# A graph, attention and mixture-of-experts layer: experts on chosen rows instead of all, 128-partition edge loads, and 119 of 391 edge columns placed by one-hot products

## The chip, the cores and the metric

The kernel runs on one core of a Trainium2 chip. The metric is the time of one execution in microseconds; the median of three runs before the change is 1317.04 us (1315.56 to 1323.51). All times below come from the profile of one execution of the kernel before.

## What is computed

There are 3125 tokens of 256 values and 50,000 edges with weights.

```python
xn = _layernorm(x, axis=-1)
x = x + _L0_gnn_ref(xn, src, dst, edge_weight, L0_gnn_weight) + _L0_mix_ref(xn[None], ...)[0]
x = x + _L0_ffn_ref(_layernorm(x, axis=-1)[None], ...)[0]

# gnn: segment sum over edges, then relu(support @ weight)
gathered = edge_val[:, None] * x[edge_col]
support = jax.ops.segment_sum(gathered, edge_row, num_segments=N_NODES)

# ffn: 8 experts of 256 -> 512 -> 256, the best two of each token, weighted by a softmax
top_vals, top_idx = jax.lax.top_k(logits, K)            # K = 2
w = jax.nn.softmax(top_vals, axis=-1)
w_full = jnp.einsum('bsk,bske->bse', w, jax.nn.one_hot(top_idx, E, dtype=w.dtype))
for e in range(E):
    h = jax.nn.gelu(jnp.einsum('bsd,dh->bsh', xn, W1[e]) + b1[e], approximate=False)
    y_e = jnp.einsum('bsh,hd->bsd', h, W2[e]) + b2[e]
    y = y + y_e * w_full[..., e, None]
```

The mix part is linear attention with 8 heads. Of the eight experts of a token only two have a weight that isn't zero.

## The kernel before

The tokens form 25 tiles of 125. The edges of a tile are gathered into C = 17 blocks of 128, so there are NB = 425 blocks, each with 128 slots.

**Stage 0, the edges.** SyncE loads source, destination and weight of the edges as tables of 128 partitions by J = 391 columns: 127 partitions in one DMA (line 390) and the rest on the last partition in another (line 391). VectorE works out tile, rank and slot of each edge (lines 916 to 953). Each edge is a record of four numbers that must go to its slot.

**Scattering and placing.** Of the 391 columns of records, CH x 17 = 323 are scattered to the table `slots` in HBM, one indirect DMA of GpSimd per column (line 491), beside the stages 1 and 2. The last JP = 68 are put into their slots by one-hot products behind stage 2 (`place`): VectorE and ScalarE build two one-hot patterns and fields per column, TensorE multiplies them into four banks (line 797). The sums go to HBM (`placed`) and are added to the scattered records later. The semaphore `stage2_done` (line 1131) waits for all scatters and for the placing.

**Stages 1 and 2** are layer norm, projections and attention, over tiles. They write `table` (the rows that edges gather) and `mixed`. Beside them the experts' weights are loaded and split into a high and a low float32r half, since each expert product is made of three float32r products (`three`, lines 811 to 813).

**Last stage.** Work goes by pairs of tiles, in a loop over pairs, each engine with its own order of the same steps. GpSimd gathers the 128 rows of a block by an indirect DMA (line 516) into one of 17 buffers; it waits for `block_added` until the sum 17 blocks back is done. ScalarE and VectorE scale the rows and split them into halves (lines 669, 1162), TensorE sums them by a one-hot matrix (lines 825, 826). After 34 blocks the pair's result x2 is normed, turned and multiplied by Wr; the route gives each token a weight per expert (`gate`). Then TensorE computes all eight experts for all 250 tokens of the pair: for each expert 24 products of 250 columns (`hidden`) and 24 of 256 (`output`), while the blocks of the next pair are summed between them. VectorE adds each expert's result times `gate` to y. The last pair is a single tile.

The sequencer of an engine hands its instructions over in order, so what stands behind a wait stands too.

Of the kernel before, what the change touches and what calls it, by code (L numbers as in the profile page):

```python
# [23 lines left out]
P = 128  # L24
# [5 lines left out]
LAST = E - (P - 1) * J  # L30
# [3 lines left out]
CH = 19  # L34
# [9 lines left out]
W2T = 2 * T  # L44
PAIRS = NT // 2
SUM_EXPERTS = 6
PART = -(-2 * C // SUM_EXPERTS)
NORM_FROM = 4
HIGH = PART
EPS = 1e-5  # L50
RSQRT_BITS = 0x5F3759DF
assert NT % 2 == 1 and NT * T == N
# [63 lines left out]
def build(nc, x, src, dst, edge_weight, w_gnn, wq, bq, wk, bk, wv, bv, wo, bo, gamma, beta, Wr, br,  # L116
          W1, b1, W2, b2, out):
    ctx = ExitStack()
    with ctx:
# [8 lines left out]
        placed = nc.dram_tensor("placed", (P, NB, 4), F32, kind="Internal").ap()  # L128
# [3 lines left out]
        extra = nc.dram_tensor("extra", (N, D), F32, kind="Internal").ap()  # L132

# [5 lines left out]
        ones = sb("ones", [P, 1])  # L139


        with ExitStack() as early:
# [35 lines left out]
        with ExitStack() as mid:  # L178
            q_t = sb("q_t", [P, KD, N], F32, mid)
            wq_s, wk_s, wv_s, wo_s, wg_s = (sb(n, [P, KD, D], F32, mid)  # L180
                                            for n in ("wq_s", "wk_s", "wv_s", "wo_s", "wg_s"))
# [23 lines left out]
            stage = sb("stage", [P, 2, NE // 4 * D * 2], F32, mid)  # L205

        with ExitStack() as late:
            iota_a = sb("iota_a", [P, WAYS * P], F32, late)
# [5 lines left out]
            sums = sb("sums", [P, NQ, WAYS, 4], F32, late)  # L214

        with ExitStack() as between:
            over_acc = sb("over_acc", [P, NT, D], F32, between)
# [4 lines left out]
        rows = sb("rows", [P, C, D], F32R)  # L222
        rows_h = sb("rows_h", [P, HIGH, D], F32R)
        onehot = sb("onehot", [P, 2, PART, T], F32R)
        slot_rec = sb("slot_rec", [P, 2, C, 4])
        slot_more = sb("slot_more", [P, 2, C, 4])
        slot_col = sb("slot_col", [P, 2, C], I32)
        mixed_in = sb("mixed_in", [P, 2, D])
        extra_in = sb("extra_in", [P, 2, D])
        x2 = sb("x2", [P, 2, D])  # L230
        z = sb("z", [P, 2, D])
# [3 lines left out]
        xf_h = sb("xf_h", [P, KD, W2T], F32R)  # L235
        xf_l = sb("xf_l", [P, KD, W2T], F32R)
        h = sb("h", [P, HC, W2T])
        h_h = sb("h_h", [P, 2, HC, W2T], F32R)
        h_l = sb("h_l", [P, 2, HC, W2T], F32R)
# [4 lines left out]
        share = sb("share", [P, 2, 4])  # L244
        gate = sb("gate", [P, 2, NE])
        gate_t = sb("gate_t", [NE, 2, T])
        y = sb("y", [P, 2, D])

        hp = ctx.enter_context(nc.psum_tensor("hp", [P, 2, HC, 256], F32))
        yp = ctx.enter_context(nc.psum_tensor("yp", [P, 2, 2, D], F32))  # L250
        agg = ctx.enter_context(nc.psum_tensor("agg", [P, 2, D], F32))
        misc = ctx.enter_context(nc.psum_tensor("misc", [P, 512], F32))
        banks = hp[:, :, :, :].rearrange("p a (b c) n -> p (a b) (c n)", b=2)

        q_p = [b[:, 0:W2T].rearrange("p (c n) -> p c n", c=KD) for b in (banks[:, 0, :], misc[:, :])]
        kv_now = [banks[:, 1, :], agg[:, :, :].rearrange("p a n -> p (a n)")]
        k_p, v_p = [b[:, 0:D] for b in kv_now], [b[:, D:2 * D] for b in kv_now]
        g_p = banks[:, 2, 0:D]
        mix_p = banks[:, 2, 0:D]
        xn_tp = banks[:, 3, 0:W2T].rearrange("p (c n) -> p c n", c=KD)  # L260
        over_p = misc[0:1, 0:1]
        before_p = banks[:, 3, 0:NT]
        NK = P + HEADS // KD
        attn_p = [banks[:, b, 0:KD * NK].rearrange("p (c n) -> p c n", c=KD) for b in range(2)]
        kv_p = [yp[:, c, :, :].rearrange("p a n -> p (a n)")[:, 0:P + 1] for c in range(KD)]

        place_p = [yp[:, 0, :, :].rearrange("p a n -> p (a n)"), yp[:, 1, :, :].rearrange("p a n -> p (a n)"),
                   agg[:, :, :].rearrange("p a n -> p (a n)"), misc[:, :]]
# [21 lines left out]
        slots_in = [sem(f"slots_in{i}") for i in range(2)]  # L290
        rest_in = [sem(f"rest_in{i}") for i in range(2)]
        row_in = [sem(f"row_in{c}") for c in range(C)]
        onehot_set, block_added, x2_set, normed, turned, xf_high, xf_low = map(sem, (
            "onehot_set", "block_added", "x2_set", "normed", "turned", "xf_high",
            "xf_low"))
        (logits_mm, diff_set, tanh_set, gate_set, gate_turned, gate_copied, bias_mm, y_begun,
         hidden_mm, h_set, h_high, h_split, expert_mm, y_added, y_stored) = map(sem, (
# [1037 lines left out]
```

## Time and profile before

| | |
|---|---|
| median of three runs | 1317.04 us |
| profiled execution, its span | 1310.7 us |
| TensorE matmul busy | 985.6 us (75%) |
| VectorE busy | 877.2 us (67%) |
| ScalarE busy | 622.6 us (48%) |
| GpSimd busy | 778.7 us (59%) |
| stage2_done, start of the last stage | 524.4 us |

The table of busy time by stage has, for each window, PE, PEld, DVE, ACT and POOL in this order, each with its number of instructions. In the profile's rows PE is TensorE, PEld its weight loads, DVE VectorE, ACT ScalarE, POOL GpSimd and SP SyncE; a q behind it is the engine's sequencer. "issue" is idle time that no semaphore explains. Two views matter here: the busy time by stage, which tells who works in which part, and the chain of waits, which tells who was waited for. A register load (TENSOR_LOAD) reads one number from memory into a register of an engine's sequencer.

### The profile page before, as it was taken

How to read it: one execution, taken by the hardware profiler on the slowest of the kernel's cores; microseconds unless marked ns; L12 is line 12 of the kernel's file. 1: busy time of each engine (PE TensorE's matmuls, PEld its weight loads, DVE VectorE, ACT ScalarE, POOL GpSimd, SP SyncE). 2: the span in 40 equal slices, each digit the busy share in tenths (PEclk: the TensorE clock that was granted, in tenths of full speed). 3: DMA queues.
4: the chain of work that ended last, by engine and by line, in shares of the span. 5: the costliest groups of instructions: out<-in, count | busy, mean ns of one | idle time of the engine just before them, and what ended most of it. 6: DMA issues, size and time to landing. Idle time of an engine off the chain costs nothing.

```text
span 1310.7 us, 25747 instructions
## 1 busy us (share of the span) xinstructions
PE 985.6 (75%) x7197; PEld 918.4 (70%) x7197; DVE 877.2 (67%) x2357; ACT 622.6 (48%) x1562; POOL 778.7 (59%) x757
## 2 busy tenths in 40 slices
PE   0002878876779000349999999999999999999998
PEld 0001666654578000239999999999999999999998
DVE  0997555556689000357778787877878788787652
ACT  0001343434379000236576566756657575665644
POOL 0057777777788777667565656556565555656000
PEclk9999999988789555559999999999999999999999
DMA  4200111136510010333333333233332323333000
GB/s 112 100 2 13 49 46 44 41 109 198 144 26 3 3 30 2 101 104 103 104 91 99 107 86 102 78 98 90 98 111 82 98 81 98 90 97 102 20 10 4
DMA packets 77953, 97.60 MB, mean 74 GB/s; under 512 B 33229, under 2 KB 61512, under 8 KB 77916
## 3 DMA queue, kind: packets, MB, share of 16 engines
q0 software_dynamic: 30736, 56.41, 15.8%
q10 hardware_dynamic: 26296, 23.20, 6.3%
q1 hardware_dynamic: 20884, 17.55, 4.4%
q8 instruction: 17, 0.28, 0.1%
q14 instruction: 20, 0.16, 0.0%
HBM read 81.24 MB, written 15.20 MB: 74 GB/s over the span
## 4 chain that ended last, share of the span: by engine, by line
PE 52%; POOL 26%; issue 10%; DVE 4%; DMA 3%; ACT 2%; SPq 1%; POOLq 1%; ACTq 0%; DVEq 0%
POOL slots L491 24%; PE yp L811 7%; PE yp L813 7%; PE yp L812 7%; PE hp L812 7%; PE hp L811 7%; PE hp L813 7%; PE agg L825 3%; PE agg L826 3%; POOL rows L516 2%; DVE seen L931 2%; ACT h L679 1%; DMA weight<-in_edge_weight 1%; PE misc L883 1%; SPq L391 1%
## 5 line engine op out<-in xcount | busy, mean ns | idle before, releaser
L516 POOL DMA_INDIRECT rows<-table,slot_col x425 | 430.3, 1013 | 261.6 <-issue 143.8
L491 POOL DMA_INDIRECT slots<-rec_buf x323 | 347.1, 1075 | 173.7 <-issue 173.4
L679 ACT ACTIVATE h<-hp,b_s 128x250 f32<-128x250 f32 (+1 forms) x416 | 167.3, 454 | 236.0 <-PE hp L813 236.0
L669 ACT ACTIVATE rows_h<-rows,slot_rec 128x256 fp32r<-128x256 f32 x425 | 180.4, 496 | 135.0 <-DMA rows<-table,slot_col 133.3
L813 PE MATMUL hp<-xf_h,w1l 128*128 128x250 f32 (+1 forms) x832 | 233.9, 281 | 0.0
L812 PE MATMUL hp<-xf_l,w1h 128*128 128x250 f32 (+1 forms) x832 | 233.4, 281 | 0.0
L811 PE MATMUL hp<-xf_h,w1h 128*128 128x250 f32 (+1 forms) x832 | 233.0, 280 | 0.0
L811 PE MATMUL yp<-w2h,h_h 128*125 128x256 f32 x800 | 226.6, 283 | 0.0
L812 PE MATMUL yp<-w2l,h_h 128*125 128x256 f32 x800 | 224.7, 281 | 0.0
L813 PE MATMUL yp<-w2h,h_l 128*125 128x256 f32 x800 | 224.7, 281 | 0.0
L825 PE MATMUL agg<-rows_h,onehot 128*125 128x256 f32 x425 | 119.5, 312 | 125.4 <-DVE rows L1162 125.3
L1244 DVE TENSOR_TENSOR h_l<-h,h_h 128x500 fp32r<-128x500 f32 (+1 forms) x208 | 134.1, 659 | 93.9 <-ACT h_h L685 88.5
L1162 DVE SCALAR_TENSOR_TENSOR rows<-rows,slot_rec,rows_h 128x256 fp32r<-128x256 f32 x425 | 176.9, 477 | 24.6 <-ACT rows_h L669 24.3
L825 PEld LDWEIGHTS agg<-rows_h,onehot 128*125 128x125 f32 x425 | 82.6, 194 | 137.0 <-issue 108.9
L812 PEld LDWEIGHTS hp<-xf_l,w1h 128*128 128x128 f32 x832 | 159.1, 191 | 0.0
L811 PEld LDWEIGHTS hp<-xf_h,w1h 128*128 128x128 f32 x832 | 158.8, 191 | 0.0
L813 PEld LDWEIGHTS hp<-xf_h,w1l 128*128 128x128 f32 x832 | 158.2, 190 | 0.0
L811 PEld LDWEIGHTS yp<-w2h,h_h 128*125 128x125 f32 x800 | 148.6, 186 | 4.3 <-issue 4.3
L812 PEld LDWEIGHTS yp<-w2l,h_h 128*125 128x125 f32 x800 | 148.6, 186 | 0.0
L813 PEld LDWEIGHTS yp<-w2h,h_l 128*125 128x125 f32 x800 | 148.6, 186 | 0.0
L685 ACT ACTIVATE h_h<-h 128x500 fp32r<-128x500 f32 (+1 forms) x208 | 126.1, 606 | 7.9
L826 PE MATMUL agg<-rows,onehot 128*125 128x256 f32 x425 | 111.1, 291 | 0.0
(177 smaller groups left out, 1521.5 us busy)
## 6 DMA issues: line engine op xcount, KB each, us to landing
stage<-in_L_ffn_W ACTq DMA_DIRECT2D x16, 512.0 KB, 5.2
rows<-table,slot_col POOLq DMA_INDIRECT x425, 2.8
x_in<-in_x ACTq DMA_DIRECT2D x50, 125.0 KB
slots<-rec_buf POOLq DMA_INDIRECT x323
extra<-zeros SPq DMA_DIRECT2D x4, 781.2 KB
table<-g_out ACTq DMA_DIRECT2D x25, 125.0 KB
mixed<-k_map ACTq DMA_DIRECT2D x25, 125.0 KB
mixed_in<-mixed SPq DMA_DIRECT2D x25, 125.0 KB
```

What stands on the lines that cost most here:

```text
L491: pool.indirect_dma_start(slots, bass.IndirectOffsetOnAxis(ap=rec_buf[:, b, c, 3:4].bitcast(I32), axis=0), rec_buf[:, b, c, :], None, boun ...
L516: pool.indirect_dma_start(rows[:, c, :].bitcast(F32), None, table, bass.IndirectOffsetOnAxis(ap=slot_col[:, b, c:c + 1], axis=0))\
L669: act.activation(rows_h[:, q % HIGH, :], rows[:, c, :].bitcast(F32), ACT.Copy, scale=slot_rec[:, b, c, 1:2]).then_inc(rows_high, 1)
L679: act.activation(h[:, c, 0:n], hp[:, e % 2, c, 0:n], ACT.Gelu, bias=b1_s[:, e, c:c + 1]).then_inc(h_set, 1)
L685: act.activation(h_h[:, e % 2, c - 1:c + 1, 0:n], h[:, c - 1:c + 1, 0:n], ACT.Copy).then_inc(h_high, 1)
L811: pe.matmul(o, lh, rh, start=start, stop=False)
L812: pe.matmul(o, lh, rl, start=False, stop=False)
L813: return pe.matmul(o, ll, rh, start=False, stop=stop)
L825: pe.matmul(agg[0:T, b, :], onehot[:, e % 2, i, :], rows_h[:, q % HIGH, :], start=c == 0, stop=False)
L826: pe.matmul(agg[0:T, b, :], onehot[:, e % 2, i, :], rows[:, c, :], start=False, stop=c == C - 1).then_inc(block_added, 1)
L1162: dve.scalar_tensor_tensor(rows[:, c, :], rows[:, c, :].bitcast(F32), slot_rec[:, b, c, 1:2], rows_h[:, (first + blocks.index((b, c))) % H ...
L1244: dve.tensor_tensor(h_l[:, e % 2, r, 0:n], h[:, r, 0:n], h_h[:, e % 2, r, 0:n].bitcast(F32), ALU.subtract).then_inc(h_split, 1)
```

## The change

**Edge loads.** The first 390 columns come as 128 partitions, the last 80 edges as one number on each of 80 partitions. The biases b1 and b2 come as rows of 8 partitions, not as single numbers spread over 128 partitions.

**Placing.** CH is 16 instead of 19: 272 columns are scattered, 119 are placed. The sums stay in SBUF (`sums_kept` reserves their room), `scattered` is loaded from `slots` in one DMA, and all 425 blocks' records are added up at once.

**Last stage.** There is no loop over pairs. `stages()` gives one list of steps, sorted by a position that counts blocks; each engine takes its own part of each step in that order. A gathered row goes to its sum as it is, in float32, in a ring of 12 buffers; the weight is in the one-hot matrix, which VectorE makes by two operations for each 6 blocks ("hot"). After a pair: x2 is stored to `out`, normed (`norm`), turned, multiplied by Wr (`logits`); ranks of the tokens in their experts' lists come from products with triangular matrices (`rank`). GpSimd writes each token's normed row, its weight and its number into its two experts' lists in HBM (`send`, 4 indirect DMAs a pair). A list of up to 56 blocks of 128 rows, each of one expert, is built from the counts (`start`, `table`): as many as are sure to be full are worked on after each pair (0, 0, 4, 8, ... 36, 39), and the other 17 after the last. For each block: SyncE reads its address into a register and loads it (`fetch`), TensorE turns it, multiplies by W1 of its expert (a register gives the expert), ScalarE applies gelu, TensorE turns the result and multiplies by W2, and GpSimd adds the 128 rows to `out` by an accumulating indirect DMA (`give`), which waits for the one before. Behind the last pair SyncE first fills up the ends of the eight lists, one register load and one DMA for each.

```diff
-LAST = E - (P - 1) * J
+FULL = E // P
+LAST = E - P * FULL
...
-CH = 19
+CH = 16
...
+        for d, name in ((0, "x2"), (1, "norm"), (6, "turn"), (8, "logits"), (12, "rank"), (14, "start"), (16, "table"), (19, "send"), (21, "landed")):
+            at.append((end + d, 1, name, p, 0))
+        lo, hi = full_slots(p - 1), full_slots(p)
+        pos = max(end + 27, pos)
...
-                sp.dma_start(t[0:P - 1, :], v[0:(P - 1) * J].rearrange("(p j) -> p j", p=P - 1)).then_inc(edges_in, 16)
-                sp.dma_start(t[P - 1:P, 0:LAST], v[(P - 1) * J:E].rearrange("(p j) -> p j", p=1)).then_inc(edges_in, 16)
+                sp.dma_start(t[:, 0:FULL], v[0:P * FULL].rearrange("(p j) -> p j", p=P)).then_inc(edges_in, 16)
...
+                    for e in range(NE):
+                        r = sp.value_load(end_at[0:1, e:e + 1], min_val=0, max_val=(NE - 1) * ROOM + N)
+                        sp.dma_start(routed[bass.ds(r, P), :], fill[:, e, :]).then_inc(fill_out, 16)
...
+                    if x_ >= RING:
+                        pool.wait_ge(block_added, x_ - RING + 1)
...
+                if name == "give":
+                    k = p
+                    pool.wait_ge(y_set, k + 1)
...
+                    if k:
+                        pool.wait_ge(y_added, 16 * k)
...
-                act.dma_start(b1_s[:, :, :], b1.rearrange("e (c p) -> p e c", p=P)).then_inc(small_in, 16)
...
+                act.dma_start(bias_in[r:r + NE, 0:HID], b1).then_inc(small_in, 16)
...
+                    pe.wait_ge(row_in[x_ % RING], 16 * (x_ // RING + 1))
+                    pe.matmul(agg[0:T, b, :], onehot[:, (p * parts_of(0) + part) % 2, q % PART, :], rows[:, x_ % RING, :],
+                              start=c == 0, stop=c == C - 1).then_inc(block_added, 1)
...
+                    e = pe.value_load(slot_e[0:1, k:k + 1], min_val=0, max_val=NE - 1)
+                    pe.wait_ge(x_low, k + 1)
...
+                    s(dve.tensor_tensor(now, iota_row[:, :].unsqueeze(1).to_broadcast([P, hi - lo, T]),
+                                        slot_row[:, lo:hi].unsqueeze(2).to_broadcast([P, hi - lo, T]), ALU.is_equal))
+                    dve.tensor_tensor(now, now, slot_w[:, lo:hi].unsqueeze(2).to_broadcast([P, hi - lo, T]), ALU.mult).then_inc(onehot_set, 1)
```

How the order on GpSimd changes in the last stage. Before, the list holds gathers alone (`rows<-table`); here is its end, from the last gather of the loop over pairs to the last tile.

```order
L516 DMA rows<-table,slot_col 128x256 [waits block_added]
L523 REGISTER_ALU
L523 COMPARE_AND_BRANCH
L516 DMA rows<-table,slot_col 128x256 [waits slots_set,block_added]
L516 DMA rows<-table,slot_col 128x256 [waits block_added] x16
L119 UNCONDITIONAL_BRANCH
```

After, for one pair in the middle: gathers, the four sends (`routed<-z`) and the gives (`out<-y`) in one list.

```order
L659 DMA rows<-table,slot_col 128x256 [waits block_added] x16
L678 DMA out<-y,x_blk 3125x256 [waits y_added,x2_stored1,y_set,x2_stored0]
L659 DMA rows<-table,slot_col 128x256 [waits block_added] x6
L678 DMA out<-y,x_blk 3125x256 [waits y_added,x2_stored1,y_set,x2_stored0]
L659 DMA rows<-table,slot_col 128x256 [waits block_added] x2
L668 DMA routed<-z,to_row 26752x258 [waits z_copied,to_row_set]
L668 DMA routed<-z,to_row 26752x258 x3
L659 DMA rows<-table,slot_col 128x256 [waits block_added] x4
L678 DMA out<-y,x_blk 3125x256 [waits y_added,x2_stored1,y_set,x2_stored0]
L659 DMA rows<-table,slot_col 128x256 [waits block_added] x6
L678 DMA out<-y,x_blk 3125x256 [waits y_added,x2_stored1,y_set,x2_stored0]
```

Between two gathers may now stand a send or a give, with what it waits for: `y_added` is the landing of the give before, `y_set` is ScalarE's copy of the block's result.

TensorE's list in the last stage. Before, the end of an expert's `hidden` products (lines 811 to 813, three halves of one product) and the first of the sums of the next pair behind them.

```order
L811 MATMUL hp<-xf_h,w1h 128x250
L812 MATMUL hp<-xf_l,w1h 128x250
L813 MATMUL hp<-xf_h,w1l 128x250
L825 MATMUL agg<-rows_h,onehot 125x256 [waits rows_low,onehot_set,x2_set]
L826 MATMUL agg<-rows,onehot 125x256
```

After, behind the last sum, the begin of the `expert` step (the product with W2) of one block; such steps follow each other for all blocks that are left.

```order
L1026 TENSOR_LOAD slot_e
L1026 ISA x2
L1031 MATMUL bank<-bias_rows,pick 128x256 [waits y_set,spare_set,h_low]
L1035 ISA
L1035 MATMUL bank<-w2h,h_h 128x256
L1036 REGISTER_ALU
L1036 MATMUL bank<-w2l,h_h 128x256
L1037 MATMUL bank<-w2h,h_l 128x256
L1035 ISA
L1035 MATMUL bank<-w2h,h_h 128x256
L1036 REGISTER_ALU
L1036 MATMUL bank<-w2l,h_h 128x256
```

Before, weights are at fixed places and nothing but matmuls stands in the list; now a register load of the expert's number and address steps (ISA, REGISTER_ALU) stand ahead of the products.

## Rows read from the trace of the kernel before

**Rows 1.** page: busy time of each engine; chain by line
```profile
PE 985.6 (75%) x7197; PEld 918.4 (70%) x7197; DVE 877.2 (67%) x2357; ACT 622.6 (48%) x1562; POOL 778.7 (59%) x757
POOL slots L491 24%; PE yp L811 7%; PE yp L813 7%; PE yp L812 7%; PE hp L812 7%; PE hp L811 7%; PE hp L813 7%; PE agg L825 3%; PE agg L826 3%; POOL rows L516 2%; DVE seen L931 2%; ACT h L679 1%; DMA weight<-in_edge_weight 1%; PE misc L883 1%; SPq L391 1%
```

**Rows 2.** by stage: window, length, busy us (instructions), clock, DMA share, GB/s
```profile
0.00:14.00 14.00, 0.00 (x0) 0.00 (x0) 2.45 (x6) 0.00 (x0) 1.26 (x9) 1.00 0.76 152
14.00:26.00 12.00, 0.00 (x0) 0.00 (x0) 0.00 (x0) 0.00 (x0) 0.00 (x0) 1.00 0.08 24
69.00:97.00 28.00, 0.00 (x0) 0.00 (x0) 27.55 (x15) 0.00 (x0) 18.32 (x4) 1.00 0.01 3
97.00:375.00 278.00, 191.35 (x917) 150.32 (x918) 174.39 (x560) 101.25 (x290) 213.34 (x213) 0.91 0.29 79
375.00:430.00 55.00, 51.82 (x259) 45.83 (x257) 52.27 (x186) 50.66 (x184) 44.53 (x34) 0.99 0.03 3
430.00:524.40 94.40, 0.00 (x0) 0.00 (x0) 0.03 (x1) 0.00 (x0) 70.95 (x73) 0.50 0.05 12
524.40:590.00 65.60, 29.15 (x84) 19.81 (x84) 32.07 (x82) 20.87 (x42) 42.60 (x43) 0.50 0.36 103
590.00:1195.00 605.00, 602.18 (x5005) 593.06 (x5005) 490.25 (x1280) 392.69 (x908) 372.39 (x368) 0.99 0.34 95
```

**Rows 3.** chain of waits in order of time: start, us, what
```profile
18.45 15.97 DMA weight<-in_edge_weight
289.17 7.02 DMA slots<-rec_buf
522.02 2.11 DMA slots<-rec_buf
666.08 1.12 PE misc L883 x4
723.07 1.12 PE misc L883 x4
```

**Rows 4.** timeline: start, us, engine, line, operation, count [idle before]
```profile
375.23 1.35 POOL L491 DMA_INDIRECT slots<-rec_buf  x1 [0.30 <-issue]
522.02 0.97 POOL L491 DMA_INDIRECT slots<-rec_buf  x1 [0.30 <-issue]
524.38 0.06 DVE L1131 MEMSET mv<- 128x4 f32 x1 [95.39 <-DMA slots<-rec_buf]
525.58 0.36 SPq L439 DMA_DIRECT2D slot_rec<-slots  x1
529.33 0.98 POOL L516 DMA_INDIRECT rows<-table,slot_col  x1 [6.34 <-DVE slot_col L1142]
1212.72 0.95 POOL L516 DMA_INDIRECT rows<-table,slot_col  x1 [0.30 <-issue]
```

**Rows 5.** placing, line 797: ns min/median/max, first and last start
```profile
L797 PE MATMUL yp<-fields,hot_a x136: 351/358/695, 370.3 to 426.1; 128*128 128x428 f32 x136
```

**Rows 6.** groups by line; 688 to 1250, then 530 to 585 us
```profile
L516 POOL DMA_INDIRECT rows<-table,slot_col x317 | 321.5, 1014 | 205.8 <-issue 113.7 <-PE agg L826 88.4 <-DVE slot_col L1142 3.7
L1156 DVE TENSOR_TENSOR onehot<-iota_row,slot_rec 128x750 fp32r<-128x750 f32 x38 | 35.6, 936 | 0.0
...
L516 POOL DMA_INDIRECT rows<-table,slot_col x39 | 38.8, 994 | 23.2 <-issue 8.5 <-PE agg L826 8.3 <-DVE slot_col L1142 6.3
```

**Rows 7.** timeline of TensorE, two float32 products of 256 columns in four records
```profile
184.09 1.03 PE L757 MATMUL hp<-wk_s,xn_t 128*125 128x256 f32 x4
184.96 1.03 PE L757 MATMUL hp<-wv_s,xn_t 128*125 128x256 f32 x4
```

**Rows 8.** the flag over_any: register load on TensorE, ns min/median/max
```profile
L327 PEldq TENSOR_LOAD <-over_any x1: 487/487/487, 524.5 to 524.5; - x1
```

**Rows 9.** DMA issues: count, KB, median us to landing
```profile
rows<-table,slot_col POOLq DMA_INDIRECT x425, 2.8
placed<-sums SPq DMA_DIRECT2D x1, 850.0 KB, 4.1
```

More of the change, by code:

```diff
@@ L43, with tiles_of @@
 KD = D // P
[L44 to L49, printed above, removed]
+PAIRS = -(-NT // 2)
+PER_PAIR = 2 * C
+PART = 6
+RING = 12
+ROOM = 26 * P
+ROW = D + 2
+EMPTY_BLOCK = NE * ROOM // P
+SLOTS = (2 * N - NE) // P + NE
+BIAS = HID + D
+SPARE_TILES = 3
+XBUF = 6
+YBUF = 3
 EPS = 1e-5
 RSQRT_BITS = 0x5F3759DF
-assert NT % 2 == 1 and NT * T == N
+assert J == FULL + 1 and P // 2 <= LAST
+assert NT % 2 == 1 and NT * T == N and N + P <= ROOM
+def tiles_of(p):
+    return 2 if p < PAIRS - 1 else 1
@@ new lines, in blocks_of, with parts_of, end_of_part, full_slots @@
+def blocks_of(p):
+    return tiles_of(p) * C
+def parts_of(p):
+    return -(-blocks_of(p) // PART)
+def end_of_part(part):
+    p, i = divmod(part, parts_of(0))
+    return p * PER_PAIR + min((i + 1) * PART, blocks_of(p))
+def full_slots(p):
+    if p < 0:
+        return 0
+    if p == PAIRS - 1:
+        return SLOTS
+    return max(0, -(-(2 * 2 * T * (p + 1) - NE * (P - 1)) // P))
+def update_of(k):
+    return next(p for p in range(PAIRS) if k < full_slots(p))
+def stages():
+    at, pos = [], 0
+    for p in range(PAIRS):
+        begin = p * PER_PAIR
+        for q in range(blocks_of(p)):
+            at.append((begin + q, 9, "sum", p, q))
+        for i in range(parts_of(p)):
+            at.append((begin + i * PART - 4, 0, "hot", p, i))
+        end = begin + blocks_of(p)
+        for d, name in ((0, "x2"), (1, "norm"), (6, "turn"), (8, "logits"), (12, "rank"), (14, "start"), (16, "table"), (19, "send"), (21, "landed")):
+            at.append((end + d, 1, name, p, 0))
+        lo, hi = full_slots(p - 1), full_slots(p)
+        pos = max(end + 27, pos)
+        for i, k in enumerate(range(lo, hi + 1)):
+            if k < hi:
+                if k == lo:
+                    at.append((pos - 1, 2, "turn_in", k, 0))
+                at.append((pos, 3, "hidden", k, 0))
+                if k + 1 < hi:
+                    at.append((pos + 2, 4, "turn_in", k + 1, 0))
+            if k > lo:
+                at.append((pos + 3, 5, "expert", k - 1, 0))
+                at.append((pos + 12, 6, "give", k - 1, 0))
+            if k < hi:
+                at.append((pos + 5, 7, "turn_hidden", k, 0))
+                at.append((pos - 5, 8, "fetch", k, 0))
+            pos += 6
+    for e in range(NE):
+        at.append((2 * PER_PAIR + 24 + 3 * e, 2, "spare", e, 0))
+    return [(name, i, j) for _, _, name, i, j in sorted(at)]
@@ L213, in build @@
             weight_l = sb("weight_l", [P, JP], F32, late)
-            sums = sb("sums", [P, NQ, WAYS, 4], F32, late)
         with ExitStack() as between:
+            sums_kept = sb("sums_kept", [P, NQ, WAYS, 4], F32, between)
             over_acc = sb("over_acc", [P, NT, D], F32, between)
@@ L243, in build @@
         top_f = sb("top_f", [P, 2, NE])
[L244 to L253, printed above, removed]
@@ L264, in build @@
[L264 to L268, printed above, removed]
+        share = sb("share", [P, 2, 2])
+        chosen = sb("chosen", [P, 2, 2, NE])
+        both = sb("both", [P, 2, NE])
@@ L471, in _ @@
+            for b in range(2):
+                sp.wait_ge(x2_stored[b], 16 * ((PAIRS + 1 - b) // 2))
+            sp.wait_ge(y_added, 16 * SLOTS)
         @block.gpsimd
@@ L507, in _ @@
             over_pool(pool)
-            def gather(t, b, k, first=False):
-                pool.wait_ge(slots_set, t + 1)
-                apart(pool, pool_passed)
-                for c in range(C):
-                    if not first:
-                        pool.wait_ge(block_added, (t - 1) * C + c + 1)
-                        apart(pool, pool_passed)
-                    pool.indirect_dma_start(
-                        rows[:, c, :].bitcast(F32), None, table,
-                        bass.IndirectOffsetOnAxis(ap=slot_col[:, b, c:c + 1], axis=0))\
-                        .then_inc(row_in[c], 16)
@@ L719, in _ @@
             pe.wait_ge(over_counted, 1)
-            pe.matmul(over_p, over_n[:, :], ones[:, :], start=True, stop=True).then_inc(over_mm, 1)
+            pe.matmul(over_p, over_n[:, :], ones[:, 0:1], start=True, stop=True).then_inc(over_mm, 1)
             pe.wait_ge(small_in, SMALL)
@@ L1166, in norms @@
[L1166 to L1182 removed]
+            by_slot = sums[:, :, :, :].rearrange("p q w r -> p (q w) r")
```

813 lines of the change are left out of this document (444 added, 369 removed).

## Prediction

> **What bounds the kernel now.** I read the page's busy line and chain first [rows 1], then the table of busy time by stage [rows 2], because the average (TensorE 75%, GpSimd 59%) belongs to no stage. Three stages stand out.
>
> Head: from 97 to 524 us the chain of waits is nearly all `slots L491` on GpSimd. TensorE, VectorE and ScalarE have finished the one-hot placing by 428 us and do nothing from 430 to 524.4 us, while GpSimd issues 73 more scatters [rows 2]. Before that, up to 34.4 us, VectorE waits for the edges: 14 to 26 us moves only 24 GB/s at a DMA share of 0.08 [rows 2], and the chain waits 15.97 us for the last edge load [rows 3].
>
> Last stage: from 590 us on TensorE is busy 602 of 605 us with 5005 matmuls, one per 0.121 us [rows 2]; all eight experts are computed for every token. GpSimd has slack there.
>
> So the time is: 34.4 us of edge load, 490 us paced by VectorE's preparation and then by the scatters, and 786 us of the last stage, bound by TensorE.
>
> **The change, step by step.** All sums go by the profiled span of 1310.7 us; the median shown is 1317.04, so 6.3 us lie around the span and are added at the end.
>
> *Edge loads.* Three loads of 127 partitions become loads of 128, and the 4096 four-byte reads of b1 become row reads. In [rows 2] the slow stretch has a DMA share of about 1/16 and 24 GB/s: one of 16 engines works. 0.58 MB at 24 GB/s is 24 us, which fills the time from the start to 34.4. The stretch before it, where the weights load beside it, ran at 152 GB/s on average. All the early bytes (1.9 MB of weights and biases, 0.6 MB of edges) at 152 GB/s would be 16 us, and the edges share the queue with them from the beginning, so I put their end at 10 us (bounds 7 and 16): **-24 us** (bounds -18 and -27). The Trainium skill, "DMA: Bandwidth & Descriptors", section "Why a DMA increments its semaphore by 16 and not by 1", says that the slowest dimension decides how many engines a load gets, one for 127 partitions and 16 for 128; the row's share agrees for 127, and the same rule would leave the 125-partition zero writes on five, as they are now. VectorE's chain behind it is unchanged, so all up to the placing moves by 24 us, less 1 us for the new split of the biases (two operations).
>
> *Placing against scattering.* Placing takes (426.1 - 370.3)/67 = 0.833 us a column [rows 5]. It begins at 370 - 23 = 347 and takes 119 columns: 118 x 0.833 = 98 us, then 3 us for four copies: 448. The scatters: 217 have started by 375 [rows 2], so by 352 here; the other 55 of 272 run beside the placing, at 1.35 + 0.30 = 1.65 us each [rows 4] and not at the 0.97 + 0.30 of the idle stretch: 91 us, plus 2 for chunk changes and 2.1 for the last landing [rows 3]: 447. Both end together, so the split is about even: the stage ends at **448** instead of 524.4, -76 us (bounds 438 and 458).
>
> *Entry.* Now 4.95 us lie between the end of the stage and the first gather [rows 4]. New there is a load of all 870 KB of slots: 4.1 us for the 850 KB of `placed` [rows 9], and 12 operations of VectorE over 425 slots and small ones, about 3 us. First gather at **458**.
>
> *Last stage, the work of TensorE.* A pair now takes 8 x 48 expert matmuls, 68 sums and some ten small ones. New: each of the 425 sums is one plain float32 product; the row pair at 184.09 and 184.96 has four records, two such products, in 0.87 us [rows 7], so 0.43 us each at full clock and 0.87 at half. Experts run only on 56 blocks of 128 chosen rows: 7 products of 512 columns, 13 of 256 and 6 transposes. By 0.121 us per 256 columns that is 0.24 x 7 + 0.121 x 13 + 6 x 0.1 = 3.9 us. Its sequencer adds two register loads of 0.49 us (0.8 with the arithmetic behind them) [rows 8] and six address steps: 26 x 0.121 + 1.6 + 1 = 5.7 us if nothing of it overlaps. Per pair: 34 x 0.43 + 4 x 5.5 + 3 = 40 us.
>
> *Last stage, the work of GpSimd.* Ahead of the last gather stand 425 gathers, 44 sends of rows to their experts' lists and 33 accumulating gives: 502 indirect DMAs, in order. A gather costs 1.014 us plus, between gathers, the issue time of 113.7/317 = 0.36 us [rows 6], 1.37 together, and 0.95 + 0.30 = 1.25 at its best [rows 4]. Sends and gives are not in the trace; scatters and gathers cost the same per 128 rows, so I give them the same price. I take 1.35 for each (the gathers' mean, less register steps that straight code does not have). A pair has 34 + 4 + 4 = 42: 57 us, against TensorE's 40. **GpSimd becomes the bound**, and at the same pace as TensorE today (666.08 to 723.07, one pair, is 57.0 us [rows 3]). The gathers take 502 x 1.35 = 678 us, to **1136** (bounds at 1.25: 1086; at 1.41, the 55 us over 39 gathers from 530 to 585 us [rows 6]: 1166).
>
> *Tail.* With the last gather only the last tile remains now. In the new kernel 18 of the 56 blocks wait for the last tile's route: how many rows an expert has is known only then. First the route: landing 2 us, sum, x2 and norm 8 us (some 20 operations), logits, rank and first table, each a hop over TensorE, 12 us, among blocks 36 and 37; then on SyncE eight register loads with a DMA behind each, at 1.25 us (0.49 for the load, 0.3 of arithmetic, 0.36 for the DMA [rows 4, 8]), and the first fetch, 4 us: **36 us** (bounds 28 and 48). Then 18 blocks at P each. P is the largest of TensorE's 3.9 to 5.7 us and of the chain of accumulating DMAs, each of which waits for the one before: 1.3 us of issue and a landing. A scatter lands 2.1 us after its start, a gather 2.8, and a scatter on busy DMA engines 7.0 [rows 3, 9]. An accumulate reads and writes, so 2.8 + 2.1 = 4.9 is my value. P = 5.5 us: **99 us** (bounds 4.5 and 8: 81 and 144). Last block to the end: 8 us.
>
> Sum: 458 + 678 + 36 + 99 + 8 = 1279, plus 6.3: **1285 us**, 2.4% less than 1317.
>
> **What it is made of.** The head gives 76 us; the last stage, in spite of two thirds of its matmuls gone, takes 821 us instead of 786, because the gathers were nearly as slow as the matmuls and the tail is new.
>
> **Rivals.**
> (a) *Slower: the tail's serial chain.* If an accumulate lands as late as the 7.0 us scatter [rows 3], P is 8.3 and the tail 149 us: 1335. If TensorE's clock stays at 0.50, as from 430 to 590 us [rows 2], P is 7.8: 1326. From P = 7.3 on there is no gain. Against it: DMA engines are idle in the tail, and TensorE has work on 70% of each block, about what it has from 97 to 375 us at a clock of 0.91 [rows 2].
> (b) *Slower or level: gathers stall.* The ring has 12 buffers instead of 17, and TensorE's list now holds waits for VectorE, ScalarE and fetches ahead of sums. At 1.41 us an item the sum is 1315, at 1.46 it is 1340. For it: the pace from 530 to 585 us; against it: there each row passed ScalarE and VectorE before its sum, which are gone.
> (c) *The one-hot operations hold GpSimd.* Each group of 6 blocks has two 0.94 us operations on VectorE instead of one [rows 6]. If GpSimd stood still during each new one, 75 x 0.94 = 70 us: 1355. The rows speak against a full stop: with some 75 such operations and hundreds of others, all 425 gathers together are only 0.064 x 425 = 27 us above 0.95 [rows 4, 6]. The Trainium skill, "SBUF — State Buffer", section "SBUF: two separate sides", calls the port that VectorE shares with GpSimd an exclusive lock on which the loser "fully blocks"; the placing's 1.35 against 0.97 us [rows 4] shows such blocking for one kind of operation, the last stage shows little.
> (d) *Faster: nothing stalls.* Items at 1.28 and P = 4.5 give 1285 - 35 - 18 = 1232.
> (e) *The edge loads don't get faster*, bound by issue: +24 us, 1309.
>
> **How the numbers follow.** Forecast as summed 0.50, (a) 0.15, (b) 0.13, (c) 0.05, (d) 0.12, (e) 0.05. One per cent, 13 us, is about what a measurement of this kernel tells from no change: 1304 and 1330. Faster: forecast, (d), and some of (a) and (b) that stays small: 0.67. Same: (e), half of (b), part of (a): 0.18. Slower: (c), the rest of (a) and (b): 0.15. The range of 1245 to 1330 leaves out half of (d), (c) and the far ends of (a) and (b).
>
> **What would show it.** In the new profile: VectorE's first copy of the edges at 10 us instead of 34.4; placing and scatters both ending at 445 to 450; gathers beginning at 458 with gaps of 0.3 us before most and TensorE busy well under 90% up to 1136; then a gap of some 36 us and 18 blocks 5.5 us apart. I am wrong if gathers wait for `block_added`, if gives lie more than 7 us apart in the tail, or if the edges still arrive after 20 us.

## The result, and the profile after

| | kernel before | changed kernel |
|---|---|---|
| median | 1320.28 us (4 runs, same chip) | 1447.34 us (4 runs, 1445.41 to 1455.73) |
| profiled span | 1310.7 us | 1445.9 us |
| ratio | | 1.0988, 95% interval 1.0941 to 1.1035 |

The changed kernel is 10% slower; 1285 was forecast and 1330 was the end of the range. Ratios and their intervals, here and below, come from fast runs alone and lie up to 0.4% from the quotient of the two medians beside them. The head of the page, its chain by line and its costliest groups (line, engine, operation, tiles, count; busy time and mean ns; idle time before them and what ended most of it), against [rows 1, 6]:

```profile
PE 961.9 (67%) x4114; PEld 706.3 (49%) x4114; DVE 701.4 (49%) x2132; ACT 321.7 (22%) x890; POOL 893.6 (62%) x819
PE bank L954 9%; DMA rows<-table,slot_col 8%; PE bank L931 7%; DMA x_blk<-routed 6%; POOL rows L659 4%; DMA out<-y,x_blk 3%; PE bank L891 3%; DMA w_in<-in_L_ffn_W 2%; PE bank L1035 2%; PE bank L1036 2%; PE bank L1037 2%; PE bank L1014 2%; DVE seen L1069 2%; SPq L594 1%; DMA x_in<-in_x 1%
L659 POOL DMA_INDIRECT rows<-table,slot_col x425 | 429.3, 1010 | 144.0 <-issue 113.9
L954 PE MATMUL bank<-rows,onehot 128*125 128x256 f32 x850 | 327.9, 505 | 134.2 <-DMA rows<-table,slot_col 121.2
L678 POOL DMA_INDIRECT out<-y,x_blk x56 | 89.3, 1595 | 222.9 <-PE bank L954 127.2
L1003 PE MATMUL bank<-ident,x_blk 128*128 128x128 f32 x112 | 26.1, 321 | 127.8 <-DMA x_blk<-routed 127.8
L668 POOL DMA_INDIRECT routed<-z,to_row x50 | 62.4, 1247 | 48.0 <-issue 35.2
```

No engine is full: TensorE fell from 75% to 67% of a longer span, GpSimd is at 62%. Two groups carry an idle time that the prediction's sum has nowhere: TensorE's transposes of a fetched block (L1003) stood still for 127.8 us until the fetch `x_blk<-routed` had landed, and GpSimd's accumulating gives (L678) stood behind TensorE for 127.2 us. They are in the main one stall, as the experiments below show.

The same by stage (start:end, length, busy time with count for each engine, granted clock, share of the DMA engines, GB/s), against [rows 2]; the fifth row is one pair of tiles, the last one is the tail:

```profile
0.00:10.00 10.00, 0.00 (x0) 0.00 (x0) 2.36 (x6) 0.00 (x0) 2.63 (x16) 1.00 0.79 247
10.00:26.00 16.00, 0.00 (x0) 0.00 (x0) 15.61 (x40) 1.28 (x1) 0.00 (x0) 1.00 0.47 166
350.00:447.00 97.00, 96.93 (x472) 83.09 (x470) 95.00 (x346) 95.61 (x347) 78.14 (x59) 0.99 0.02 2
449.00:459.90 10.90, 0.00 (x0) 0.00 (x0) 4.84 (x13) 0.00 (x0) 0.00 (x0) 0.63 0.23 80
961.30:1033.80 72.50, 48.11 (x204) 35.31 (x203) 27.40 (x86) 9.08 (x19) 45.40 (x42) 0.77 0.38 94
1360.00:1440.00 80.00, 72.37 (x408) 55.57 (x406) 20.23 (x46) 29.84 (x62) 24.72 (x16) 1.00 0.31 47
```

VectorE is busy from 10 us on, TensorE, VectorE and ScalarE are full in the placing, and then a pair takes 72.5 us in which TensorE is busy for 48 and GpSimd for 45 us. The marks of the gather phase, in the timeline of GpSimd (start, duration, idle time before and what ended it), against [rows 4]; the first row is the last scatter but one, and the idle time in the second puts the end of the last at 445.8:

```profile
442.98 1.35 POOL L633 DMA_INDIRECT slots<-rec_buf  x1 [0.30 <-issue]
...
459.95 0.99 POOL L659 DMA_INDIRECT rows<-table,slot_col  x1 [14.14 <-DVEq L1285]
...
982.75 0.95 POOL L659 DMA_INDIRECT rows<-table,slot_col  x1 [0.30 <-issue]
996.39 1.60 POOL L678 DMA_INDIRECT out<-y,x_blk  x1 [12.69 <-PE bank L954]
998.29 0.98 POOL L659 DMA_INDIRECT rows<-table,slot_col  x1 [0.30 <-issue]
...
1291.10 0.95 POOL L659 DMA_INDIRECT rows<-table,slot_col  x1 [0.30 <-issue]
```

So the time divides as follows. The first gather comes at 459.95 us (forecast 458). The gathers last until 1291.1: **831 us instead of 678**. From there to the end it is 155 us (forecast 143). Pair 0 took 46 us, pairs 1 and 2 took 54 and 55, pair 3 took 66, and pairs 4 to 11, the ones in which blocks of experts run, 71 to 74 us each (from gather 34p to gather 34p + 34). Each of these pairs has a row like the one with 12.69 us, with 11.8 to 13.8 us.

What happens there is seen in the timelines of SyncE and of TensorE, the two of the same stretch, and in the windows of it:

```profile
975.73 0.34 SPq L576 DMA_DIRECT2D out<-x  x1
976.12 0.77 SPq L567 DMA_DIRECT2D mixed_in<-mixed  x1
976.93 1.27 SPq L568 DMA_DIRECT2D extra_in<-extra  x1
980.42 2.58 SPq L595 DMA_DIRECT2D x_blk<-routed  x2
```

```profile
974.97 0.70 PE L954 MATMUL bank<-rows,onehot 128*125 128x256 f32 x2 [0.95 <-DVE x L1305]
990.26 0.69 PE L1003 MATMUL bank<-ident,x_blk 128*128 128x128 f32 x2 [14.60 <-DMA x_blk<-routed]
990.74 1.06 PE L954 MATMUL bank<-rows,onehot 128*125 128x256 f32 x2
```

```profile
975.80:981.00 5.20, 0.00 (x0) 0.00 (x0) 4.68 (x20) 0.00 (x0) 3.98 (x5) 0.66 0.45 115
981.00:984.00 3.00, 0.00 (x0) 0.00 (x0) 0.31 (x2) 0.00 (x0) 2.09 (x3) 0.50 0.77 240
984.00:987.00 3.00, 0.00 (x0) 0.00 (x0) 0.00 (x0) 0.00 (x0) 0.00 (x0) 0.50 0.51 161
987.00:990.30 3.30, 0.04 (x1) 0.04 (x1) 0.00 (x0) 0.00 (x0) 0.00 (x0) 0.50 0.20 66
```

SyncE's list has the step `x2` ahead of the fetch of a pair's third block. So it waits for `x2_set`, issues the store of x2 and the loads of `mixed` and `extra` (250 KB each, which the expectations call 256, on 125 partitions), and only then, at 980.42, the fetch, which lands at 990.26, 9.8 us later. All 56 fetches (minimum, median and maximum of their line) show that most do not meet this:

```profile
DMA to landing us min/median/max: 2.0/2.3/10.4
```

TensorE's in-order list has that block's turn ahead of the next pair's sums and stands still from 975.7 to 990.3; its granted clock falls to 0.50. GpSimd stands at the give of an earlier block, with the next gathers behind it. From 984 to 987 us no engine does anything.

Theory: the position of the fetch on SyncE, and its slow landing beside the three transfers, cost 14 us in each pair. Rivals: GpSimd is the bound through gives of 1.6 us; TensorE is it at a clock of 0.77.

### The profile page after: what moved, and what is told of

Its sections match the earlier page's. It is cut to its first block, busy times and chain, and to the rows that moved or that the text cites. A ratio compares the mean times of both kernels' runs of the same rounds, so it can differ in the third digit from the quotient of the medians.

```text
span 1445.9 us, 17694 instructions
## 1 busy us (share of the span) xinstructions
PE 961.9 (67%) x4114; PEld 706.3 (49%) x4114; DVE 701.4 (49%) x2132; ACT 321.7 (22%) x890; POOL 893.6 (62%) x819
## 4 chain that ended last, share of the span: by engine, by line
PE 37%; DMA 22%; DVE 17%; issue 11%; POOL 5%; SPq 3%; ACT 3%; ACTq 1%; POOLq 0%; DVEq 0%
PE bank L954 9%; DMA rows<-table,slot_col 8%; PE bank L931 7%; DMA x_blk<-routed 6%; POOL rows L659 4%; DMA out<-y,x_blk 3%; PE bank L891 3%; DMA w_in<-in_L_ffn_W 2%; PE bank L1035 2%; PE bank L1036 2%; PE bank L1037 2%; PE bank L1014 2%; DVE seen L1069 2%; SPq L594 1%; DMA x_in<-in_x 1%
## 5 line engine op out<-in xcount | busy, mean ns | idle before, releaser
L659 POOL DMA_INDIRECT rows<-table,slot_col x425 | 429.3, 1010 | 144.0 <-issue 113.9
L954 PE MATMUL bank<-rows,onehot 128*125 128x256 f32 x850 | 327.9, 505 | 134.2 <-DMA rows<-table,slot_col 121.2
L954 PEld LDWEIGHTS bank<-rows,onehot 128*125 128x125 f32 x850 | 181.0, 243 | 224.5 <-DMA rows<-table,slot_col 148.0
L678 POOL DMA_INDIRECT out<-y,x_blk x56 | 89.3, 1595 | 222.9 <-PE bank L954 127.2
L1003 PE MATMUL bank<-ident,x_blk 128*128 128x128 f32 x112 | 26.1, 321 | 127.8 <-DMA x_blk<-routed 127.8
L931 PE MATMUL bank<-fields,hot_a 128*128 128x428 f32 x476 | 99.0, 371 | 3.1 <-ACT fields L806 3.1
L931 PEld LDWEIGHTS bank<-fields,hot_a 128*128 128x128 f32 x476 | 85.0, 192 | 17.4 <-DVE hot_a L1255 3.8
L1003 PEld LDWEIGHTS bank<-ident,x_blk 128*128 128x128 f32 x112 | 17.0, 165 | 138.0 <-DMA x_blk<-routed 132.1
L1035 PE MATMUL bank<-w2h,h_h 128*128 x224 | 83.1, 371 | 0.0
L1036 PE MATMUL bank<-w2l,h_h 128*128 x224 | 75.4, 337 | 0.0
L1037 PE MATMUL bank<-w2h,h_l 128*128 x224 | 75.0, 335 | 0.0
L891 PE MATMUL bank<-w_in,xn_t 128*125 128x256 f32 x300 | 74.2, 400 | 0.0
L1298 DVE TENSOR_TENSOR onehot<-onehot,slot_w 128x750 f32<-128x750 f32 (+1 forms) x75 | 67.5, 900 | 2.6
L1035 PEld LDWEIGHTS bank<-w2h,h_h 128*128 128x128 f32 x224 | 54.6, 244 | 9.4 <-issue 5.2
```

Source lines behind the costliest of these rows:

```text
L659: pool.indirect_dma_start(rows[:, x_ % RING, :], None, table, bass.IndirectOffsetOnAxis(ap=slot_col[:, x_:x_ + 1], axis=0))\
L678: pool.indirect_dma_start(out, bass.IndirectOffsetOnAxis(ap=x_blk[:, k % XBUF, D + 1:ROW].bitcast(I32), axis=0), y[:, k % YBUF, :], None, ...
L891: m = pe.matmul(o[0:T, :], xn_t[:, b, k, :], w[:, k, :], start=k == 0, stop=k == KD - 1)
L931: m = pe.matmul(place_p[k][:, 0:4 * NQ], hot_a[:, u, k * P:(k + 1) * P], fields[:, u, :, :].rearrange("p f n -> p (f n)"), start=isinstanc ...
L954: pe.matmul(agg[0:T, b, :], onehot[:, (p * parts_of(0) + part) % 2, q % PART, :], rows[:, x_ % RING, :], start=c == 0, stop=c == C - 1).th ...
L1035: pe.matmul(y_p, h_h[:, k % 2, c, :], high, start=False, stop=False)
```

## Experiments

**The head alone, on the kernel before.**

```diff
-LAST = E - (P - 1) * J
+FULL = E // P
+LAST = E - P * FULL
...
-CH = 19
+CH = 16
...
-  sp.dma_start(t[0:P - 1, :], v[0:(P - 1) * J]...)
-  sp.dma_start(t[P - 1:P, 0:LAST], v[(P - 1) * J:E]...)
+  sp.dma_start(t[:, 0:FULL], v[0:P * FULL]...)
+  sp.dma_start(t[0:LAST, FULL:J], v[P * FULL:E]...)
...
```

> The kernel before with only the head of the change: edge loads of 128 partitions and 16 columns of 17 sets scattered (272 scatters, 119 columns placed); the last stage, and the reads of b1, stay as before. In the changed kernel the first gather lies at 460 us, in the kernel before at 529. If the head is worth the same alone, the first gather lies at 455 to 465 us and the time is 1320 - 70 = 1250 us (0.947). If the gain needs the other parts (the b1 read as rows), some of the 24 us of the edges stays lost: 1270 to 1280 us. Then the last stage of the change alone costs 1447 - 1250 = about 195 us, not the 127 that the two kernels differ by.

Measured: 1244.94 us against 1315.01, ratio 0.9439 (0.9397 to 0.9481). Its first gather and a window of its last stage:

```profile
458.99 0.98 POOL L518 DMA_INDIRECT rows<-table,slot_col  x1 [18.29 <-DVE slot_col L1144]
```

```profile
600.00:1120.00 520.00, 517.62 (x4327) 510.01 (x4326) 422.36 (x1099) 336.17 (x777) 316.37 (x311) 1.00 0.34 94
```

The whole head gain is there without the rest: 70 us. The old last stage keeps its 57.0 us a pair at a full clock. So the new last stage costs 1447 - 1245 = 202 us, and the old last stage behind the new head is the fastest kernel of the study.

**Only the edge loads, on the kernel before.** The same diff without the line of `CH`.

> The kernel before with the edge loads of 128 partitions alone; still 323 scatters and 68 placed columns, b1 read as before. The prediction gives the edge loads 24 us and the new split of the columns the other 52. If the scatters start early with the edges, nothing in the last 95 us (scatters alone) hides a gain: the first gather comes at 529 - 24 = 505 us, the time is 1315 - 24 = 1291 us (0.982), and the head's remaining 46 us (1291 to 1245) belong to the columns. If the four-byte reads of b1 still hold the queue, the gain is below 15 us.

Measured: 1290.65 against 1315.81 us, ratio 0.98 (0.9768 to 0.9833).

```profile
507.22 0.98 POOL L518 DMA_INDIRECT rows<-table,slot_col  x1 [6.28 <-DVE slot_col L1144]
```

The loads give 22 us to the first gather and 25 us to the time, as forecast; the columns give the other 46. Both runs keep the old reads of b1, and the first gather of the head alone comes at 458.99 us against 459.95 in the changed kernel, so these reads cost nothing that can be seen.

**The fetch earlier.** In the changed kernel's plan:

```diff
+        soonest = end + 22
...
-                at.append((pos - 5, 8, "fetch", k, 0))
+                at.append((max(soonest, pos - 12), 8, "fetch", k, 0))
```

> The changed kernel with one number of the plan changed: the fetch of a block stands up to 12 places ahead of its use instead of 5 (as soon as its table is there), so that SyncE issues the third block's fetch before it waits for x2_set and before the three transfers of 256 KB. Theory: TensorE's list stands still for 10 to 14 us a pair behind the third block's fetch, and the sums, the gives and the gathers queue behind it. Then pairs 4 to 11 shrink from 72 to about 58 us, the last gather comes at 1291 - 9 x 14 = about 1165 us, and the time is about 1320 us (0.91 of the changed kernel, 1.00 of the kernel before). Rival, GpSimd is the bound through its gives of 1.6 us: pairs stay at 70 to 72 us and the time at 1447. Rival, TensorE is the bound at its low clock: the wait for x_blk goes, pairs stay above 68 us. A gain below 50 us speaks for one of the rivals.

Measured: 1335.8 us, 1.0135 of before (1.0073 to 1.0197): 112 us less than the changed kernel from one step of the plan (the two medians come from different calls, whose kernels before differ by 5 us). None of TensorE's larger waits is for `x_blk` any more; the four fetches of a pair go out in a row, ahead of the three transfers. The rows are SyncE's in one pair, the landings of all fetches, and a window of one pair to set beside the one at 961.30 above:

```profile
902.44 3.86 SPq L596 DMA_DIRECT2D x_blk<-routed  x4
930.93 0.34 SPq L577 DMA_DIRECT2D out<-x  x1
...
DMA to landing us min/median/max: 2.0/2.5/3.5
...
922.50:982.20 59.70, 50.11 (x204) 35.12 (x203) 27.23 (x86) 9.08 (x19) 45.86 (x43) 0.76 0.46 115
```

GpSimd's costs and its waits in that kernel:

```profile
L660 POOL DMA_INDIRECT rows<-table,slot_col x425 | 430.3, 1012 | 149.8 <-issue 107.0 <-DVEq L1286 20.5 <-PE bank L955 18.3
L679 POOL DMA_INDIRECT out<-y,x_blk x56 | 89.9, 1606 | 107.0 <-DMA out<-y,x_blk 36.6 <-ACT y L845 33.0 <-PE bank L955 18.8
L669 POOL DMA_INDIRECT routed<-z,to_row x50 | 62.6, 1252 | 44.1 <-issue 31.2 <-DVE to_row L1377 10.5 <-PE bank L955 1.8
```

The gives' wait behind TensorE went from 127.2 to 18.8 us; the mean durations did not move. Pairs 4 to 11 take 59 to 63 us, and from 920 to 985 us the timeline has GpSimd with gaps of 0.30 us and two of 0.6 and 1.0. Its items add up to 34 x 1.31 + 4 x 1.55 + 4 x 1.91 = 58.4 us. Both rivals fall as causes of the 72 us: the gives cost as much as before, and the pair is 12 us shorter at the same granted clock (0.76 against 0.77). GpSimd becomes the bound once the stall is gone.

**The transfers on ScalarE's queue.** Position of the fetches unchanged:

```diff
-                if name == "x2":            # on sp
-                    sp.wait_ge(x2_set, 2 * p + n)
-                    sp.dma_start(out[lo:hi, :]..., x2...)
-                        rest(p + 1)
...
+                if name == "x2":            # on act
+                    act.wait_ge(x2_set, 2 * p + n)
+                    act.dma_start(out[lo:hi, :]..., x2...)
+                        load_rest(act, p + 1)
```

> The changed kernel with the x2 store and the two loads of mixed and extra (256 KB each) issued on ScalarE's queue at the same step of the plan, instead of on SyncE's; the fetches stay where they are. SyncE then no longer waits for x2_set ahead of the third block's fetch, and the fetch does not queue behind the 768 KB on its own queue; the bytes and the moment at which they move stay about the same. If the order and the queue are the cause: pairs of about 58 to 60 us, about 1330 us (0.92 of the changed kernel). If the shared transfer engines are the cause, whichever queue issues: the fetch still lands some 8 us late and the time stays within 30 us of 1447. If GpSimd or the clock is the bound: 1447.

Measured: 1346.41 us, 1.0199 of before (1.0132 to 1.0267); pairs of 60 us in the middle of the phase. Without a wait for `x2_set` in its list, SyncE issues the four fetches in a row long before their use (903 to 906 us, the transfers at 929), so this run removes the wait and the meeting with the transfers together, as the one before it.

**The same, with SyncE waiting as before.** One wait is put back, so that the fetch meets the transfers, but on another queue:

```diff
+                if name == "x2":
+                    sp.wait_ge(x2_set, 2 * p + tiles_of(p))
```

> As the run with the three transfers of 256 KB on ScalarE's queue, but SyncE waits for x2_set at the same place as in the changed kernel, so the third block's fetch goes out beside those transfers, on another queue. In the changed kernel TensorE stood still for 4.6 us until this fetch was issued and for 9.8 us until it landed. If the fetch was slow because it stood behind the transfers on one queue: it lands after 2 to 4 us, the wait for x2_set of about 5 us a pair stays, and the time is 1346 + 9 x 4 = about 1380 us. If the transfer engines themselves were full, whichever queue issues: it lands after 8 to 10 us and the time is 1430 to 1447 us.

Measured: 1402.57 us (1393.29 to 1415.52), 1.0688 of before (1.0627 to 1.0749). Neither number was met. A fetch is now issued 0.4 us after the load of `mixed` on the other queue; TensorE's row for it stands below the two issues:

```profile
951.64 0.47 ACTq L511 DMA_DIRECT2D mixed_in<-mixed  x1
952.03 0.33 SPq L590 DMA_DIRECT2D x_blk<-routed  x1
...
960.17 0.69 PE L1005 MATMUL bank<-ident,x_blk 128*128 128x128 f32 x2 [8.91 <-DMA x_blk<-routed]
```

It lands 8.1 us after its issue although SyncE issued no other DMA in the 25 us before it. The slow landing comes from the transfers beside it and not from the order on one queue. What went is the time of SyncE's issues: pairs fell from 72 to between 65 and 68 us. My expectation had wrongly kept these 4.6 us in both cases.

**The transfers cut.** In the changed kernel, each of the three transfers as one of 112 and one of 13 partitions, order unchanged:

```diff
-  sp.dma_start(mixed_in[0:T, 0:n, :], mixed[lo:hi, :]...)
...
+  for u, v in ((0, 112), (112, T)):
+      sp.dma_start(mixed_in[u:v, 0:n, :], mixed[lo:hi, :]...[u:v, :, :])
...
```

> The changed kernel with each of the transfers of 125 partitions (x2 out, mixed and extra in) cut into one of 112 and one of 13 partitions; the order of the issues is unchanged and SyncE issues three more a pair. If the third block's fetch is late because 768 KB move at 240 GB/s ahead of it on a part of the transfer engines, the landing of that fetch shrinks from 9.8 to about 5 us, a pair by 5 us and the time to about 1447 - 9 x 5 = 1400 us. If it is late because SyncE reaches it late (after x2_set and three issues), the time stays within 15 us of 1447, or grows by the extra issues.

Measured: 1393.83 us, 1.0566 of before (1.0518 to 1.0614). The landings of the fetches and TensorE's waits for them (us in total, times, longest), first in this kernel and then in the one before it:

```profile
DMA to landing us min/median/max: 2.0/2.4/4.6
...
PE bank L1005 <- DMA x_blk<-routed: 75.6, 10, 8.3
```

```profile
DMA to landing us min/median/max: 1.9/2.2/10.5
...
PE bank L1005 <- DMA x_blk<-routed: 81.8, 10, 11.3
```

The cut ends the late landings (4.6 instead of 10.4 us at most) and keeps most of the late issue (3.8 us from the first store to the fetch, at 949.90 and 953.69, instead of 4.7); the run before ended the issues ahead of the fetch and keeps the late landings. They take 52 and 46 us off the 127.8, the early fetch takes all of it. So the 12.8 us of each of the ten waits are some 5 us until the issue and some 5 us of landing in excess of the 2.3; the rest is a fetch's own time. The excess comes with the shape of the transfers, since their bytes and their place are the same. In the first 5.2 us of them the DMA share was 0.45 at 115 GB/s, and in the last 3.3 us before the fetch landed it was 0.20; cut, they keep more of the DMA engines busy from the start (the first 5.3 us of them, with 1.5 us of the fetch):

```profile
949.90:955.20 5.30, 0.45 (x2) 0.00 (x0) 4.77 (x21) 0.00 (x0) 4.08 (x5) 0.50 0.84 228
```

The Trainium skill, "DMA: Bandwidth & Descriptors", section "Why a DMA increments its semaphore by 16 and not by 1", lets a transfer use the largest number of engines up to 16 that divides the slowest dimension of both its sides; by that rule it is 5 for 125 partitions, 16 for 112 and 13 for 13. The landings and these shares agree, but the trace does not show the engines one by one.

**Both mendings.** Fetch early, and the transfers on ScalarE's queue.

> Both mendings at once: fetches early, and the x2 store and the two loads of 256 KB on ScalarE's queue. Each alone gave 1336 and 1346 us with pairs of 60 us, against the 58 us that GpSimd's own items add up to. If both remove the same stall, nothing adds up: 1325 to 1340 us. If each leaves a stall of its own, pairs fall to 58 us and the time to about 1315.

Measured: 1332.08 us, 1.0116 of before (1.0088 to 1.0144). Pairs still take 60 to 64 us. They remove one stall, and nothing adds up.

**Gives that overwrite.** With the early fetch:

```diff
-   y[:, k % YBUF, :], None, bounds_check=N - 1, oob_is_err=True,
-   compute_op=ALU.add).then_inc(y_added, 16)
+   y[:, k % YBUF, :], None, bounds_check=N - 1, oob_is_err=True).then_inc(y_added, 16)
```

> The changed kernel with the fetches early (as in the run with the early fetch) and with gives that overwrite rows of out instead of adding to them, so the result is not the reference's; the number and the order of the DMAs, and the wait of each for the one before, stay. Price of the accumulate: if it is the adding that costs, the give falls from 1.60 us on GpSimd to about 1.2 (the send's price) and lands 2.1 to 2.8 us after its start instead of 3.8: a pair gives back 4 x 0.4 = 1.6 us, the tail's pace goes from 4.75 to about 4.0 us (then TensorE's 4 to 4.5 us a block bounds it): 8 x 1.6 + 18 x 0.6 = 24 us less than 1336, so 1312. If the pace stays at 4.7, it is the hop itself or TensorE, and the time stays at about 1330.

Measured: 1317.73 us, 1.000 of before (0.9975 to 1.0024), against 1335.8 with the early fetch alone. A give and its landing, first with the accumulate (changed kernel), then without:

```profile
L678 POOL DMA_INDIRECT out<-y,x_blk x56: 1545/1605/1829, 706.6 to 1440.2; - x56
...
DMA to landing us min/median/max: 3.7/3.8/4.6
```

```profile
L679 POOL DMA_INDIRECT out<-y,x_blk x56: 972/1017/1023, 690.9 to 1311.3; - x56
...
DMA to landing us min/median/max: 2.4/2.5/5.9
```

The accumulate costs 0.59 us on GpSimd and 1.3 us of landing. The gather phase shrank from 725 to 714 us (11 pairs x 1 us). The 33 gives in it, each 0.59 us cheaper, are 19 us, of which about half came back, so GpSimd is not the only bound at that pace. The tail went only from 143 to 141 us: with the serial chain shortened its blocks lie 4.9 us apart in its second half, as they did before, and the chain of waits there (1265 to 1285 us) is TensorE with 0.6 us of VectorE in each block. So the tail stands on two bounds of nearly the same size, and my expected 4.0 us a block was wrong.

**Half of the gathers as plain reads.** With the early fetch; every second buffer of rows gets the table's first 128 rows:

```diff
+                    if x_ % 2:
+                        pool.dma_start(rows[:, x_ % RING, :], table[0:P, :]).then_inc(row_in[x_ % RING], 16)
+                        continue
```

> The changed kernel with the fetches early and every second gather of the last stage replaced by a plain read of the first 128 rows of the table into the same buffer (same bytes, same queue, the result is not the reference's): 212 indirect DMAs less for GpSimd. Theory: with the fetch early, GpSimd is the bound at 34 x 1.29 + 4 x 1.5 + 4 x 1.95 = 58 us a pair; then a pair falls to what TensorE needs, by the forecast 40 us, by its busy time of 50 us at a clock of 0.76 rather 45 to 52, and the time to 1336 - 11 x 10 = about 1220 us. Rival, TensorE at a low clock is the bound already: pairs stay at 58 to 60 us and the time above 1315.

Measured: 1253.51 us, ratio to before 0.9494 (0.9451 to 0.9537). GpSimd's new items, and two pairs in one window:

```profile
L661 POOL DMA_DIRECT2D rows<-table x212 | 143.5, 677 | 1.2 <-PE bank L958 0.8 <-issue 0.4
```

```profile
869.00:978.30 109.30, 84.63 (x406) 62.48 (x405) 55.42 (x174) 18.14 (x38) 79.46 (x85) 0.91 0.48 125
```

With about 11 us less of issue for GpSimd in each pair, a pair fell from 60 to 54.6 us. So GpSimd was the bound at 60, and TensorE at a low clock was not; but what comes next lies just below, at 54.6 and not at the forecast 40: TensorE is busy for 42.3 us of each pair even at a clock of 0.91, and idle for the other 12. GpSimd too stands still there, for 7.5 us behind TensorE at one give of each pair (the one at 894.78 us and the one at 949.50). What sets this wait was not tested; the chain of waits goes to and fro between sums, landings of rows and VectorE's norm.

## Why the prediction was wrong, by its own steps

- **Edge loads, placing against scattering, entry: right.** VectorE's work starts at about 10 us, the scatters end at 446 and the placing at 449, the first gather is at 459.95 (458 forecast). The edge loads alone measure -25 us, the columns another -46, together -70. Rival (e) is out.
- **GpSimd's work in the last stage: this step failed.** The prediction multiplied 502 items by 1.35 us as if nothing else stopped the queue, and got 678 us; measured are 831. It had read one item's price about right: 58.4/42 = 1.39 with the measured prices, which makes 698, and the early fetch measured 725 (pair 3 takes 64 us, with 13.4 us of waiting before its sends beside the one-time `spare` steps, and small waits make the rest). The other 106 us are the stall. The prediction followed the lists of GpSimd and TensorE and, before the tail, not that of SyncE, where the third block's `fetch` stands behind `x2`.
- **Rival (b) had the mechanism and not its size.** It named waits for fetches ahead of sums in TensorE's list, at 0.13 and at most 1.46 us an item; 831/502 is 1.66. Its price was scaled from the old kernel's pace and never worked out from the two lists. Its other half, the ring of 12, is not seen: no wait for a free buffer is among GpSimd's large ones.
- **TensorE 40 us a pair: too small.** It is busy for 48 us at a clock of 0.77 and 42 at 0.91, and a pair still took 54.6 with half the gathers cheap. "GpSimd becomes the bound" holds only with the stall removed (60 us a pair), and by a margin of 5 us, not 17. The "two thirds of its matmuls gone" are less in the trace's records: one pair had 474 before (666.08 to 723.07 us) and has 204 now, in which each of the new float32 sums stands as two.
- **Tail: 143 forecast, 155 measured, with two errors that partly cancel.** From the last gather to the give of block 36 (at 1341.93) are 50.8 us instead of 36 for the route: block 38's fetch goes out only behind the eight register loads and their DMAs (at 1333.8), and blocks 36 and 37 wait in TensorE's list behind it. The last 19 steps between gives take 98.3 us, 5.2 each and 4.6 to 5.0 late in the tail, against 18 of 5.5; the end takes 5.6 instead of 8. With the early fetch it is 41 + 96 + 6 = 143. Rival (a) is out: the accumulate lands in 3.8 us and the clock is 1.00. The 5.5 us itself did not follow from the prediction's own terms. With 1.3 us of issue and its 4.9 us of landing the chain is 6.2, as (a) adds up the same chain, and TensorE's 5.7 counts each of the 26 products and transposes at 0.121 us where the line before had 3.9 us for them, so it is 6.5. Both are too large beside the 4.6 to 5.0 measured, so here luck helped.
- **Rival (c) is out:** gathers average 1010 ns with twice the one-hot operations of VectorE beside them, 1014 in [rows 6].
- **Rival (d) is out:** its 1.28 us an item was not reached even with the stall gone (58.4/42 = 1.39 without any waits).
- **The sign** would have been wrong without the stall too: mended, the kernel is 1.2 to 1.4% slower than before, since the new last stage takes 725 + 143 = 868 us against 786. The difference to the 821 forecast is 47 us, all of it in the gather phase. Both mended kernels lie within 2% of the one before, and neither is a gain.

## What to carry to other kernels

Write out, for every engine that issues DMAs, what stands ahead of the step in its list, and follow each in-order list to the next one: a fetch five places ahead of its use in one list was no lead at all where the same list waited for a result of the stage behind. Cutting more than half of a stage's matmuls buys nothing where the next resource stands at the same pace, so ask for the second bound's price before the first one's saving, and try the parts of a change apart: here one part was worth 70 us and the other cost 200.

## What was not expected of the hardware

- Three transfers of 250 KB on 125 partitions slowed another DMA of 129 KB from 2.3 us to 8 to 10 us, on the same queue and on another one, at a DMA share of 0.77 and 240 GB/s in the stretch in which the fetch was under way; cut into 112 and 13 partitions they left it at 4.6 at most.
- An accumulating indirect DMA of 128 rows of 256 floats holds GpSimd for 1.60 us and lands after 3.8, a plain one 1.00 (mean) and 2.5; a scatter of 125 rows of 258 floats 1.25; a plain, direct read of 128 rows from GpSimd's queue 0.68, with hardly a gap before it.
- TensorE's granted clock fell to 0.50, the lower of its two levels, within a stall of 14 us, and was 0.77 over a pair with 48 us of work in 72; the same kernel with the stall gone and the gathers halved was granted 0.91.
